# A decoder of two layers on eight cores: kept products moved into a wait, rough scores between two groups of keys, sums over two chunks, and a residual laid in a gap

## The chip, the cores and the metric

The program runs on the eight cores of one Trainium2 chip, one batch entry on each, with no traffic between cores. Each core has TensorE (matrix products into PSUM, eight banks of 512 columns), VectorE, ScalarE, GpSimd (no access to PSUM) and SyncE, which work through their own queues in program order and wait for each other on semaphores. The metric is the device time of the slowest core in microseconds (us), the median of the runs.

## The reference

Per batch entry `x` is 128 rows by 128 columns and the context 120 by 128. Six blocks are added to `x`, each on its normalised rows, all in float32:

```
x = x + linear_attention(norm(x))             # 16 heads of 8
x = x + cross_attention_0(ctx, norm(x))       # 16 heads of 64, queries from x, keys/values from ctx and x
x = x + experts(norm(x))                      # 32 experts, 8 of them weighted per row, and a shared one
x = x + retention(norm(x))                    # 8 heads of 128, half of each head rotated, decay, group norm
x = x + cross_attention_1(ctx, norm(x))       # 8 heads of 64, keys of ctx rotated
x = x + feed_forward(rms_norm(x))             # ternary weights, gelu
```

In a cross attention the keys and values of the context (120 rows) and of `x` (128 rows) stand behind each other; scores, softmax over the 248 keys, weighing of the values, and a projection. The experts' part is `sum_e w[t, e] * (down_e + bd[e]) + shared + bd_s`. In the retention `silu(Q) @ silu(K)^T` is taken over 64 rotated and 64 kept columns of each head.

## The kernel before

The kernel is one straight program per core; every queue's order is the order in which the code writes it. All weights stay in SBUF; their loads are issued at the start and have landed by about 36 us. `keep_warm` gives TensorE products with a tile of ones where it would stand still; `lay` adds a tile into PSUM by a product with the identity. A product in float32 shows as two passes in the profile (so 4 products as x8), one of 128 columns taking 0.112 us from start to start.

**Experts** (TensorE from 44 to 57 us). `hidden(name, j)` multiplies gate and up weights for four pairs of experts, ScalarE applies silu, VectorE multiplies (`hidden` there), `spread(j)` repeats the row weights over the experts' columns, VectorE's `weighted(j)` multiplies them in, `experts_out(j)` adds the group into bank 7. Bank 7 begins with the residual: GpSimd's `biased(2, "bd_s")` adds the shared bias to `res[1]`, and `lay(bank(7), resb[2])` stands between `hidden("wu", 2)` and the turned row weights. `tail` holds 32 rows of weights, 32 rows of zeros and 64 rows of the shared expert; it multiplies `rest` (the biases `bd`, zeros, the shared weights).

**Retention** (60 to 70 us). TensorE makes q and k (rotated quarters, then kept halves) and v. ScalarE applies silu to the kept halves (`re_qks`, `re_kks`); VectorE rotates, ScalarE applies silu to the rotated ones (`re_qrs`, `re_krs`). `four_scores(g)` takes the kept products of four heads, waits for the rotated ones, and takes these. Head 4 and 5 stand in banks 6 and 7, which before hold the rotated keys and the first half of v.

**Second attention** (`cross(1, XATT1)`, 76 to 89 us), 8 heads in two units of four. `queries_keys(g)` makes queries and keys of a group (two products each); ScalarE copies the queries twice (`aq_r` rounded, `aq`), VectorE copies the keys of group 0 twice and of group 1 once (`ak_r`), ScalarE the other copy of group 1 (`ak`). `guard(u)` takes rough scores of a unit from the rounded copies; VectorE takes their row maxima (`maxima(u)`, `nmax`) and spreads them on a diagonal (`diag`). `scores(u)` takes the exact scores, `take_off(u)` subtracts the maxima, ScalarE exponentiates into `p_c` (context) and `p_l` (rows of x). The sums over the keys of unit 0 are taken over `p_s = p_c + p_l` (GpSimd), of unit 1 over `p_t` (VectorE's addition). ScalarE makes the inverse by logarithm and exponential in one buffer each (`ln_sum`, `inverse`), VectorE multiplies it to the weighed values (`o_t`), and `project` closes. TensorE's order there is: both `queries_keys`, `guard(0)`, `values`, `guard(1)`, `scores(0)`, `take_off(0)`, `scores(1)`, `take_off(1)`, `weigh(0)`, `sums(0)`, `sums(1)`, `weigh(1)`, `project`. `guard(1)` waits for `at_k_out` of group 1, the copy `ak`, since it writes the banks in which the second group's queries and keys stood.

Of the kernel before, what the change touches and what calls it, by code (L numbers as in the profile page):

```python
# [32 lines left out]
ACT = mybir.ActivationFunctionType  # L33
# [3 lines left out]
S, D = 128, 128  # L37
# [37 lines left out]

ROWS, NROWS = columns(("g_o0", D), ("b_o0", D), ("bd_s", D), ("gnw", D), ("gnb", D),
                      ("decay", 128), ("cosA", S), ("sinA", S), ("cosX", S2), ("sinX", S2))
# [50 lines left out]
def build_program():  # L128
# [13 lines left out]
    with ctx:  # L142
        def sb(name, shape, dt=F32):
            return ctx.enter_context(nc.sbuf_tensor(name, shape, dt))
# [18 lines left out]
        res = [sb(f"res{i}", [S, D]) for i in range(5)]  # L163
        resb = {i: sb(f"resb{i}", [S, D]) for i in range(1, 4)}
        gk = sb("gk", [128, 3])
# [70 lines left out]
        def bank(i, n=BANK, rows=slice(0, 128)):  # L236
            return psum[rows, i * BANK:i * BANK + n]
# [27 lines left out]
        def unit_no(a, u):  # L265
            return a * UNITS[0] + u
# [63 lines left out]
        def _(pe):  # L330
            mm, tr = nc.tensor.matmul, nc.tensor.transpose

            def one(out, w, m):

                return mm(out, w, m, start=True, stop=True)  # L335

            def keep_warm(columns, b):

                for at in range(0, columns, BANK):
                    n = min(BANK, columns - at)  # L340
                    one(bank(b, n), warm_b[:], wide(warm_b[:], n // S))
# [95 lines left out]
            def cross(a, stage):  # L437
# [5 lines left out]

                def queries_keys(g):
# [7 lines left out]
                    for b, name in ((2, "q"), (3, "k")):  # L452
# [68 lines left out]
                def sums(u):  # L521


                    n = unit_no(a, u)
                    if 0 < u < units - 1:
                        pe.wait_ge(s["at_log"], n)
                    if u < units - 1:
                        pe.wait_ge(s["at_added"], added_no(a, u) + 1)
                        p = p_s
                    else:  # L530
                        pe.wait_ge(s["at_joined"], a + 1)
                        p = p_t
                    for h, half in enumerate(halves):
                        last = one(sums_in(a, u)[half, :], ones_f[:, 0:HD], p[:, 2 * h * S:2 * (h + 1) * S])
                    last.then_inc(s["at_sums"], 1)
# [31 lines left out]

                for g in range(2):
                    queries_keys(g)
                guard(0)  # L570
                values()
# [32 lines left out]
            pe.wait_ge(s["ln_var"], EXPERTS + 1)  # L604
            keep_warm(3 * BANK, 7)
            turn_h(EXPERTS, 0)
# [40 lines left out]
            for j in range(3):  # L647
                hidden("wg", j)
                hidden("wu", j)
            pe.wait_ge(s["bias_ok"], 2)  # L650
            lay(bank(7, D), resb[2][:])
            pe.wait_ge(s["mo_w"], 1)
# [116 lines left out]
        def _(dve):  # L769
# [9 lines left out]
            def add(out, a, b):  # L779
                return V.tensor_tensor(out, a, b, ALU.add)  # L780
# [31 lines left out]
            V.memset(share[:], 1.0 / DFF)  # L812
            V.memset(tail[E:EI, :], 0.0)
            V.memset(half_p[:], 0.5)
# [68 lines left out]
            def cross(a, stage):  # L883
# [40 lines left out]
                keys(0)  # L924
                keys(1, (0,))
                for u in range(units):
# [3 lines left out]
                if a == 0:  # L930
                    ternary(0, "up", (0, 1))
                dve.wait_ge(s["at_probs"], unit_no(a, units - 1) + 1)
                add(p_t[:], p_c[1][:], p_l[1][:]).then_inc(s["at_joined"], 1)
                if a == 0:
                    ternary(0, "up", (2,))
# [151 lines left out]
            link(mul(xn[:], gx[:], row("gnw")))  # L1087
            dve.wait_ge(s["bias_ok"], 3)
            dve.wait_ge(s["gn_rstd"], 1)
# [38 lines left out]
        def _(act):  # L1128
# [77 lines left out]
            def cross(a):  # L1206
# [134 lines left out]
        def _(pool):  # L1341
# [55 lines left out]
            root(EXPERTS)  # L1397
            pool.wait_ge(s["ln_norm"], EXPERTS)
            biased(2, "bd_s")

# [39 lines left out]
def _layout(a):  # L1440
# [20 lines left out]
    for name, key in (("bq", "L0_attn_bq"), ("g_x0", "L0_xattn_g_x"), ("b_x0", "L0_xattn_b_x"), ("g_l0", "L0_xattn_g_l"),  # L1461
# [11 lines left out]
        "bias": np.concatenate([a[k] for k in ("L0_attn_bk", "L0_attn_bv", "L0_ffn_br", "L0_attn_bo")])[None, :],  # L1473
        "rows": pack(ROWS, NROWS, bd_s=repeated(a["L0_ffn_bd_s"]), g_o0=repeated(a["L0_xattn_g_o"]),
                     b_o0=repeated(a["L0_xattn_b_o"]),
# [6 lines left out]
                    wu=a["L0_ffn_Wu"].transpose(1, 0, 2).reshape(D, -1)),  # L1482
        "down": pack(DOWN, NDOWN, rest=np.concatenate([a["L0_ffn_bd"], np.zeros((EI - E, D), f), a["L0_ffn_Wd_s"]]),
                     wd=a["L0_ffn_Wd"].reshape(EPAIRS, 128, D).transpose(1, 0, 2).reshape(128, -1)),
# [25 lines left out]
```

## Time and profile before

| | |
|---|---|
| runs | 103.15, 101.31, 101.05 us; median 101.31 |
| the profiled execution | 100.26 us |
| its span on the slowest core, first to last instruction | 98.7 us |
| spans of the eight cores | 97.5 to 98.7 us |
| busy: TensorE | 91.4 us (93%), filling products with ones among them |
| busy: VectorE, ScalarE, GpSimd | 55.4, 48.9, 21.1 us |

What is not span in the profiled execution, 1.6 us, lies around the first and last instruction. A row of the timeline gives a start, a time, an engine, the line of the kernel, the operation, output and inputs, and how many equal ones were merged; "idle before" is how long the engine stood still ahead of it, and who released it. The end of a product is modelled and overlaps with the next. In the chain of waits "issue" is time in which the engine waited for nothing that the profile shows.

### The profile page before, as it was taken

The page shows a single profiled execution, that of the slowest core. Times are in us where ns is not written, and L with a number is a line of the kernel's source. Part 1 is how long each engine was busy: PE and PEld are TensorE (multiplying, and loading weights), DVE is VectorE, ACT ScalarE, POOL GpSimd, SP SyncE. Part 2 cuts the span into 40 slices and gives each one's busy share as a digit, 9 for nine tenths or more (in the row PEclk, how much of TensorE's full clock was granted, in tenths as well). Part 3 has the DMA queues.
Part 4 walks back from the last instruction along what each step waited for, and adds up shares of the span by engine and source line. Part 5 has one row for each costly group of instructions (what it writes and reads, how often), then busy time and mean ns, then how long its engine had stood idle before and what let it go on. Part 6 is the DMA issues. An engine that isn't in the chain of part 4 may idle for free.

```text
span 98.7 us, 2286 instructions; the slowest of 8 cores (97.5 to 98.7 us)
## 1 busy us (share of the span) xinstructions
PE 91.4 (93%) x729; PEld 67.1 (68%) x729; DVE 55.4 (56%) x171; ACT 48.9 (50%) x108; POOL 21.1 (21%) x32
## 2 busy tenths in 40 slices
PE   4999999999999999979999989999998999799980
PEld 1467595967777759639999937948643876573570
DVE  4366133478848594625969853945463594234241
ACT  0604259853975649689776000398020535680170
POOL 5240023800550600279100021005002103202000
PEclk9999999999999999999999999999999999999999
DMA  0899999999999820000000000000000000000000
GB/s 13 179 273 275 237 305 335 296 357 327 330 354 351 321 120 0 0 7 0 0 3 0 0 0 10 0 0 0 7 0 0 0 0 0 3 3 7 0 0 27
DMA packets 2601, 10.22 MB, mean 104 GB/s; under 512 B 292, under 2 KB 1181, under 8 KB 1949
## 3 DMA queue, kind: packets, MB, share of 16 engines
q1 hardware_dynamic: 2013, 9.20, 29.0%
q10 hardware_dynamic: 576, 0.87, 3.5%
q8 instruction: 6, 0.10, 0.4%
q14 instruction: 6, 0.05, 0.2%
HBM read 10.01 MB, written 0.07 MB: 102 GB/s over the span
## 4 chain that ended last, share of the span: by engine, by line
PE 70%; DVE 11%; issue 8%; ACT 6%; POOL 1%; POOLq 1%; DVEq 1%; ACTq 0%
PE psum L335 37%; PE psum L555 4%; PE psum L517 3%; PE psum L503 3%; PE psum L353 3%; PE psum L359 3%; PE psum L506 2%; PE psum L720 2%; PE psum L486 2%; PE psum L644 2%; PE psum L564 2%; PE psum L365 2%; DVE o_t L783 2%; PE psum L349 1%; PE psum L707 1%
## 5 line engine op out<-in xcount | busy, mean ns | idle before, releaser
L335 PE MATMUL psum<-warm_b 128*128 128x512 bf16 (+1 forms) x66 | 18.8, 416 | 1.7 <-DVE warm_b L808 1.5
L335 PEld LDWEIGHTS psum<-warm_b 128*128 128x128 bf16 x66 | 6.7, 106 | 8.5 <-issue 4.7
L1347 POOL TENSOR_TENSOR rstd<-ag,half_n 128x1 f32<-128x1 f32 x6 | 3.3, 542 | 32.7 <-DVE ag L793 27.1
L1134 ACT ACT_TABLE_LOAD x6 | 7.7, 1283 | 3.1 <-DVE v L823 3.0
L1390 POOL TENSOR_TENSOR p_s<-p_c,p_l 128x512 f32<-128x512 f32 x4 | 5.1, 1279 | 16.0 <-ACT p_l L1228 13.6
L335 PE MATMUL psum<-hT,moe_sb 128*128 128x128 f32 x66 | 8.0, 277 | 0.0
L335 PEld LDWEIGHTS psum<-hT,moe_sb 128*128 128x128 f32 x66 | 7.6, 192 | 0.0
L901 DVE TENSOR_REDUCE nmax<-psum 128x4 f32<-128x992 f32 x6 | 7.1, 1186 | 0.6 <-PE psum L486 0.5
L335 PEld LDWEIGHTS psum<-hT,xat_sb 128*128 128x128 f32 x48 | 5.5, 192 | 1.3 <-issue 1.3
L783 DVE TENSOR_TENSOR arena<-psum,rows_sb 128x512 f32<-128x512 f32 (+1 forms) x7 | 4.0, 609 | 3.7 <-PE psum L707 2.3
L335 PE MATMUL psum<-hT,xat_sb 128*128 128x128 f32 x48 | 5.8, 278 | 0.2 <-DVE hT L1098 0.2
L1306 ACT ACTIVATE arena<-psum 128x512 f32<-128x512 f32 x2 | 1.2, 598 | 9.5 <-PE psum L335 9.5
L1363 POOL TENSOR_TENSOR wv_lo<-xat_sb,wv_hi 128x512 fp32r<-128x512 f32 x3 | 3.8, 1273 | 9.5 <-ACT wv_hi L1175 9.5
L783 DVE TENSOR_TENSOR o_t<-psum,inverse 128x128 f32<-128x128 f32 x12 | 2.9, 285 | 4.8 <-ACT inverse L1240 4.8
L975 DVE SCALAR_TENSOR_TENSOR arena<-psum,con_sb,arena 128x128 f32<-128x128 f32 x16 | 4.7, 343 | 1.4 <-ACT arena L1289 1.4
L555 PE MATMUL psum<-p_c,v_c 120*64 120x128 f32 x48 | 5.0, 281 | 0.3 <-DVE o_t L783 0.2
L503 PE MATMUL psum<-aq,ak 64*120 64x128 f32 x48 | 5.2, 289 | 0.0
L1289 ACT ACTIVATE arena<-psum,con_sb 128x128 f32<-128x128 f32 x16 | 4.5, 362 | 1.2 <-PE psum L335 1.1
L503 PEld LDWEIGHTS psum<-aq,ak 64*120 64x120 f32 x48 | 3.6, 179 | 1.9 <-issue 1.9
L555 PE MATMUL psum<-p_l,v_l 128*64 128x128 f32 x48 | 4.8, 272 | 0.0
L506 PE MATMUL psum<-aq,ak 64*128 64x128 f32 x48 | 4.7, 272 | 0.0
L891 DVE CAST ak_r<-psum 128x512 fp32r<-128x512 f32 (+1 forms) x4 | 2.2, 558 | 4.4 <-PE psum L335 4.3
(231 smaller groups left out, 195.7 us busy)
## 6 DMA issues: line engine op xcount, KB each, us to landing
xat_sb<-xat SPq DMA_DIRECT2D x3, 512.0 KB, 9.5
ret_sb<-ret SPq DMA_DIRECT2D x1, 1536.0 KB, 25.5
xat_sb<-xat SPq DMA_DIRECT2D x1, 1280.0 KB, 16.3
moe_sb<-moe SPq DMA_DIRECT2D x1, 1104.0 KB, 19.2
down_sb<-down SPq DMA_DIRECT2D x1, 1088.0 KB, 22.8
moe_sb<-moe SPq DMA_DIRECT2D x1, 1024.0 KB, 21.6
rows_sb<-rows SPq DMA_DIRECT2D x1, 632.0 KB, 11.8
xat_sb<-xat ACTq DMA_DIRECT2D x1, 512.0 KB, 6.3
```

What stands on the lines that cost most here:

```text
L335: return mm(out, w, m, start=True, stop=True)
L503: mm(bank(b + h, rows=slice(0, S2))[:, i * S:(i + 1) * S], ak[half, p, 0:S2], aq[half, p, :], start=(i == 0), stop=False, skip_group_check ...
L506: mm(bank(b + h)[:, (2 + i) * S:(3 + i) * S], ak[half, p, S2:KEYS], aq[half, p, :], start=False, stop=False, skip_group_check=True)
L555: last = mm(weighed_in(a, u, i)[half, :], v[a][:, 4 * u + 2 * i + h, :], p[u % 2][0:rows_, at:at + S], start=((i == 0 or u == units - 1) a ...
L783: return V.tensor_tensor(out, a, b, ALU.mult)
L901: V.tensor_reduce(out, src, AX_X, ALU.max, negate=True).then_inc(s["at_max"], 1)
L975: V.scalar_tensor_tensor(out=out, in0=up, scalar=b, in1=g, op0=ALU.add, op1=ALU.mult)\
L1134: A(warm[:, at:at + 1], ones_f[0:1, 0:1], func)
L1289: A(si[:, j, i * S:(i + 1) * S], bank(1 + j % 2)[:, i * S:(i + 1) * S], ACT.Silu, bias=vec("bg", 4 * j + i)).then_inc(s["mo_silu"], 1)
L1347: P.tensor_tensor(rstd[:, 0:1], ag[:, 1:2], half_n[:], ALU.pow).then_inc(s["ln_rstd"], 1)
L1363: P.tensor_tensor(wv_lo[:, at], part(tile, table, "v", i * BANK, BANK), wv_hi[:, at].bitcast(F32), ALU.subtract).then_inc(s["wv_lo"], 1)
L1390: P.tensor_tensor(p_s[:], p_c[u % 2][:], p_l[u % 2][:], ALU.add).then_inc(s["at_added"], 1)
```

## The change

Five edits. Line numbers from here on move by up to 20 in the changed kernel.

1. *Kept products.* `four_scores` is split. The kept products of heads 4 and 5 are taken behind those of heads 0 to 3, ahead of the wait for the rotated quarters; those of 6 and 7 where they were.
2. *Rough scores between the groups.* In the second attention `queries_keys` takes the names to do: queries and keys of group 0, queries of group 1, `guard(0)`, keys of group 1. VectorE no longer copies the keys of group 1; ScalarE makes both copies.
3. *Sums.* In the second attention VectorE's addition for the last unit goes; TensorE sums over `p_c` and `p_l`, adding into the same bank.
4. *Residual.* `lay(bank(7), res[1])` takes the place of one of three filling products behind the statistics ahead of the experts. GpSimd's `biased(2, "bd_s")` goes, the waits for it too; `bd_s` becomes a row of `rest`, multiplied by rows of ones in `tail`.
5. *Load.* The row tables lose `bd_s` (128 columns, 64 KB).

```diff
@@ retention, TensorE
-            def four_scores(g):
-                for h in range(4 * g, 4 * g + 4):
+            def kept_scores(heads):
+                for h in heads:
                     head_scores(h, r_kept, halves[h % 2], h // 2, True)
-                pe.wait_ge(s["re_qrs"], 1)
-                pe.wait_ge(s["re_krs"], 1)
+            def rotated_scores(g):
...
-            four_scores(0)
+            kept_scores(range(4))
+            pe.wait_ge(s["re_vs"], 1)
+            pe.wait_ge(s["re_krot"], 2)
+            kept_scores((4, 5))
+            pe.wait_ge(s["re_qrs"], 1)
+            pe.wait_ge(s["re_krs"], 1)
+            rotated_scores(0)
             pe.wait_ge(s["re_vs"], 2)
-            four_scores(1)
+            kept_scores((6, 7))
+            rotated_scores(1)
@@ cross attention, TensorE
-                for g in range(2):
-                    queries_keys(g)
-                guard(0)
+                queries_keys(0)
+                if a == 1:
+                    queries_keys(1, "q")
+                    guard(0)
+                    queries_keys(1, "k")
+                else:
+                    queries_keys(1)
+                    guard(0)
@@ sums(u), TensorE
+                    else:
+                        pe.wait_ge(s["at_probs"], n + 1)
+                        parts = ((p_c[u % 2], S2), (p_l[u % 2], S))
@@ ahead of the experts, TensorE
-            keep_warm(3 * BANK, 7)
+            lay(bank(7, D), res[1][:])
+            keep_warm(2 * BANK, 1)
...
-            pe.wait_ge(s["bias_ok"], 2)
-            lay(bank(7, D), resb[2][:])
@@ cross attention, ScalarE
-                    act.wait_ge(s["at_k_r"], group_no(a, 1) + 1)
+                    act.wait_ge(s["at_k_out"], group_no(a, 0) + 1)
...
-                    A(ak[:, n:2 * n, S2:KEYS], split(bank(5, n * S), n), ACT.Copy).then_inc(s["at_k_out"], 1)
+                    for k, done in ((ak_r, "at_k_r"), (ak, "at_k_out")):
+                        A(k[:, n:2 * n, S2:KEYS], split(bank(5, n * S), n), ACT.Copy).then_inc(s[done], 1)
```

TensorE's queue at the start of the second attention, in brackets the semaphores waited for (`hT,xat_sb` are queries and keys, `ak_r,aq_r` the rough scores, `wv` the values). Before:

```order
L335 MATMUL psum<-hT,xat_sb 128x128 [waits h_ok]
L335 MATMUL psum<-hT,xat_sb 128x128 x7
L486 MATMUL psum<-ak_r,aq_r 128x256 [waits cx_k1_r,at_q_r,at_k_r]
L486 MATMUL psum<-ak_r,aq_r 128x256 x3
L359 MATMUL psum<-wv_lo,h_hi_sb 128x512 [waits h_lo,wv_lo]
```

In the changed kernel:

```order
L335 MATMUL psum<-hT,xat_sb 128x128 [waits h_ok]
L335 MATMUL psum<-hT,xat_sb 128x128 x5
L487 MATMUL psum<-ak_r,aq_r 128x256 [waits cx_k1_r,at_q_r,at_k_r]
L487 MATMUL psum<-ak_r,aq_r 128x256 x3
L335 MATMUL psum<-hT,xat_sb 128x128 x2
L359 MATMUL psum<-wv_lo,h_hi_sb 128x512 [waits h_lo,wv_lo]
L359 MATMUL psum<-wv_hi,h_lo_sb 128x512
L359 MATMUL psum<-wv_hi,h_hi_sb 128x512
L487 MATMUL psum<-ak_r,aq_r 128x256 [waits at_q_out,at_k_out,at_q_r,at_k_r]
```

The rough scores of unit 0, with their wait for the cast keys, stand ahead of the last two products of keys; what follows keeps its order and its waits.

VectorE's queue from the copied keys of group 0 to the last statistics. In the changed kernel:

```order
L910 COPY ak<-psum 128x2x128
L920 TENSOR_REDUCE nmax<-psum 128x4 [waits at_guard]
L802 TENSOR_TENSOR diag<-con_sb,nmax 128x512 [waits at_scores,at_max]
L920 TENSOR_REDUCE nmax<-psum 128x4 [waits at_guard]
L802 TENSOR_TENSOR diag<-con_sb,nmax 128x512 [waits at_scores,at_max]
L802 TENSOR_TENSOR o_t<-psum,inverse 128x128 [waits at_inverse,at_weighed]
L802 TENSOR_TENSOR o_t<-psum,inverse 128x128
L802 TENSOR_TENSOR o_t<-psum,inverse 128x128 [waits at_inverse,at_weighed]
L802 TENSOR_TENSOR o_t<-psum,inverse 128x128 [waits at_weighed]
L1123 BN_STATS st<-psum 128x6 [waits at_out]
L1125 COPY res<-psum 128x128
L1127 BN_AGGR ag<-st 128x2 [waits v_link]
```

Against before, a cast with its wait for `at_k` ahead of the first maxima and the addition `p_t` with its wait for `at_probs` behind the second diagonal are gone, four instructions with the waits. ScalarE's queue there, in the changed kernel:

```order
L1268 ACTIVATE ak_r<-psum 128x2x128 [waits at_k,at_k_out]
L1268 ACTIVATE ak<-psum 128x2x128
L1271 ACTIVATE v_l<-psum 128x512 [waits at_v]
L1246 ACTIVATE p_c<-psum 120x512 [waits at_weighed,at_added,at_scores]
L1247 ACTIVATE p_l<-psum 128x512
L1246 ACTIVATE p_c<-psum 120x512 [waits at_weighed,at_added,at_scores]
L1247 ACTIVATE p_l<-psum 128x512
L1255 ACTIVATE ln_sum<-psum 128x256 [waits at_sums,at_inverse]
L1259 ACTIVATE inverse<-ln_sum 128x256 [waits at_normed,at_log]
```

The first row is new, one instruction more ahead of everything behind it; the two waits ahead of it were two before as well.

## Rows read from the trace of the kernel before

**Rows 1.** The page: granted clock in 40 slices, and the chain's shares by engine

```profile
PEclk9999999999999999999999999999999999999999
PE 70%; DVE 11%; issue 8%; ACT 6%; POOL 1%; POOLq 1%; DVEq 1%; ACTq 0%
```

**Rows 2.** The chain of waits around 10.2 us: start us, us, what

```profile
10.22 0.02 DVEq L859
10.24 0.46 issue
```

**Rows 3.** Line L969, waits of VectorE between 49.9 and 50.35 us: duration ns, first and last

```profile
L969 DVEq EVENT_SEMAPHORE  x1: 21/21/21, 50.3 to 50.3; - x1
```

**Rows 4.** Line L1238, ScalarE's wait ahead of the inverse, 85.45 to 85.8 us

```profile
L1238 ACTq EVENT_SEMAPHORE  x1: 17/17/17, 85.7 to 85.7; - x1
```

**Rows 5.** DMA queues between 88.5 and 89.0 us: packets, MB, share

```profile
q14 instruction: 1, 0.01, 4.5%
```

**Rows 6.** Timeline of TensorE in the second attention: start us, us, line, operation, count

```profile
76.33 2.02 PE L335 MATMUL psum<-hT,xat_sb 128*128 128x128 f32 x16 [0.23 <-DVE hT L1098]
78.28 0.50 PE L486 MATMUL psum<-ak_r,aq_r 64*128 64x256 f32 x4
...
79.72 0.51 PE L486 MATMUL psum<-ak_r,aq_r 64*128 64x256 f32 x4
...
80.68 0.42 PE L506 MATMUL psum<-aq,ak 64*128 64x128 f32 x4
81.03 0.73 PE L517 MATMUL psum<-diag,ones_r 128*128 128x512 f32 x2
...
84.58 0.65 PE L335 MATMUL psum<-p_s,ones_f 128*64 128x256 f32 x4
85.75 0.65 PE L335 MATMUL psum<-p_t,ones_f 128*64 128x256 f32 x4 [0.52 <-DVE p_t L780]
```

**Rows 7.** Timeline of VectorE in the same stretch

```profile
77.56 0.42 DVE L891 CAST ak_r<-psum 128x256 fp32r<-128x256 f32 x1 [1.38 <-PE psum L335]
...
78.89 1.19 DVE L901 TENSOR_REDUCE nmax<-psum 128x4 f32<-128x992 f32 x1
80.19 0.69 DVE L783 TENSOR_TENSOR diag<-con_sb,nmax 128x512 fp32r<-128x512 f32 x1
...
89.30 0.18 DVE L1108 BATCH_NORM_AGGREGATE ag<-st 128x2 f32<-128x6 f32 x1
```

**Rows 8.** Timeline of ScalarE in the same stretch

```profile
77.10 0.38 ACT L1213 ACTIVATE aq_r<-psum 128x256 fp32r<-128x256 f32 x1 [0.52 <-PE psum L335]
77.39 0.38 ACT L1214 ACTIVATE aq<-psum 128x256 f32<-128x256 f32 x1
...
78.97 0.39 ACT L1248 ACTIVATE ak<-psum 128x256 f32<-128x256 f32 x1 [0.32 <-DVE ak_r L891]
...
81.86 0.60 ACT L1227 ACTIVATE p_c<-psum 120x512 f32<-120x512 f32 x1 [1.49 <-PE psum L517]
...
85.39 0.38 ACT L1236 ACTIVATE ln_sum<-psum 128x256 f32<-128x256 f32 x1 [0.57 <-PE psum L335]
...
87.08 0.42 ACT L1240 ACTIVATE inverse<-ln_sum 128x256 f32<-128x256 f32 x1
```

**Rows 9.** Timeline of GpSimd in the same stretch

```profile
83.15 1.29 POOL L1390 TENSOR_TENSOR p_s<-p_c,p_l 128x512 f32<-128x512 f32 x1 [5.97 <-ACT p_l L1228]
```

**Rows 10.** Timeline of TensorE in the retention: kept products of heads 4 to 7, then rotated

```profile
66.96 0.71 PE L696 MATMUL psum<-arena 64*128 64x128 f32 x8
67.61 0.73 PE L707 MATMUL psum<-arena 32*128 32x128 f32 x16
```

**Rows 11.** Experts: the residual's product in the chain, then TensorE's and VectorE's timelines

```profile
49.83 0.22 PE psum L345 x2
...
55.13 1.09 PE L644 MATMUL psum<-down_sb,arena 128*128 128x128 f32 x8
...
54.25 0.69 DVE L783 TENSOR_TENSOR arena<-arena,psum 128x512 f32<-128x512 f32 x1
```

More of the change, by code:

```diff
@@ L74 @@
 BIAS, NBIAS = columns(("bk", D), ("bv", D), ("br", E), ("bo", D))
-ROWS, NROWS = columns(("g_o0", D), ("b_o0", D), ("bd_s", D), ("gnw", D), ("gnb", D),
+ROWS, NROWS = columns(("g_o0", D), ("b_o0", D), ("gnw", D), ("gnb", D),
                       ("decay", 128), ("cosA", S), ("sinA", S), ("cosX", S2), ("sinX", S2))
@@ L163, in build_program @@
         res = [sb(f"res{i}", [S, D]) for i in range(5)]
-        resb = {i: sb(f"resb{i}", [S, D]) for i in range(1, 4)}
+        resb = {i: sb(f"resb{i}", [S, D]) for i in (1, 3)}
         gk = sb("gk", [128, 3])
@@ L442, in cross, with queries_keys @@
                 h_ready(stage)
-                def queries_keys(g):
+                def queries_keys(g, names=("q", "k")):
                     n = PAIRS[a] // 2
@@ L451, in queries_keys @@
                         pe.wait_ge(s["cx_k0_out"], 4)
-                    for b, name in ((2, "q"), (3, "k")):
+                    for name in names:
+                        b = 2 + (name == "k")
                         for i in range(n):
@@ L528, in sums @@
                         pe.wait_ge(s["at_added"], added_no(a, u) + 1)
-                        p = p_s
-                    else:
[L531 to L534, printed above, removed]
+                        parts = ((p_s, S),)
+                    elif a == 0:
+                        pe.wait_ge(s["at_joined"], 1)
+                        parts = ((p_t, S),)
+                    else:
+                        pe.wait_ge(s["at_probs"], n + 1)
+                        parts = ((p_c[u % 2], S2), (p_l[u % 2], S))
+                    for i, (p, rows_) in enumerate(parts):
+                        for h, half in enumerate(halves):
+                            last = mm(sums_in(a, u)[half, :], ones_f[0:rows_, 0:HD],
+                                      p[0:rows_, 2 * h * S:2 * (h + 1) * S], start=(i == 0), stop=(i == len(parts) - 1),
+                                      skip_group_check=True)
                     last.then_inc(s["at_sums"], 1)
@@ L812, in _ @@
             V.memset(share[:], 1.0 / DFF)
-            V.memset(tail[E:EI, :], 0.0)
+            V.memset(tail[E:EI, :], 1.0)
             V.memset(half_p[:], 0.5)
@@ L924, in cross @@
                 keys(0)
-                keys(1, (0,))
+                if a == 0:
+                    keys(1, (0,))
                 for u in range(units):
@@ L931, in cross @@
                     ternary(0, "up", (0, 1))
-                dve.wait_ge(s["at_probs"], unit_no(a, units - 1) + 1)
-                add(p_t[:], p_c[1][:], p_l[1][:]).then_inc(s["at_joined"], 1)
-                if a == 0:
+                    dve.wait_ge(s["at_probs"], units)
+                    add(p_t[:], p_c[1][:], p_l[1][:]).then_inc(s["at_joined"], 1)
                     ternary(0, "up", (2,))
@@ L1087, in _ @@
             link(mul(xn[:], gx[:], row("gnw")))
-            dve.wait_ge(s["bias_ok"], 3)
+            dve.wait_ge(s["bias_ok"], 2)
             dve.wait_ge(s["gn_rstd"], 1)
@@ L1397, in _ @@
             root(EXPERTS)
-            pool.wait_ge(s["ln_norm"], EXPERTS)
-            biased(2, "bd_s")
             for i, name in ((0, "cosX"), (1, "sinX")):
@@ L1473, in _layout @@
         "bias": np.concatenate([a[k] for k in ("L0_attn_bk", "L0_attn_bv", "L0_ffn_br", "L0_attn_bo")])[None, :],
-        "rows": pack(ROWS, NROWS, bd_s=repeated(a["L0_ffn_bd_s"]), g_o0=repeated(a["L0_xattn_g_o"]),
+        "rows": pack(ROWS, NROWS, g_o0=repeated(a["L0_xattn_g_o"]),
                      b_o0=repeated(a["L0_xattn_b_o"]),
@@ L1482, in _layout @@
                     wu=a["L0_ffn_Wu"].transpose(1, 0, 2).reshape(D, -1)),
-        "down": pack(DOWN, NDOWN, rest=np.concatenate([a["L0_ffn_bd"], np.zeros((EI - E, D), f), a["L0_ffn_Wd_s"]]),
+        "down": pack(DOWN, NDOWN, rest=np.concatenate([a["L0_ffn_bd"], np.asarray(a["L0_ffn_bd_s"])[None, :],
+                                                            np.zeros((EI - E - 1, D), f), a["L0_ffn_Wd_s"]]),
                      wd=a["L0_ffn_Wd"].reshape(EPAIRS, 128, D).transpose(1, 0, 2).reshape(128, -1)),
```

## The prediction

> **What bounds the kernel now.** I read the chain of waits first. Its head gives TensorE 70% of the span, VectorE 11%, ScalarE 6% and GpSimd 1%, and 8% is "issue"; the clock row grants TensorE 9 tenths or more of its speed in every slice [rows 1]. Much of TensorE's share is products with a tile of ones that only fill gaps, so the share alone says little: each of the change's places has to be read by what ends last there. For that I read the timelines of the engines over the second attention (76 to 90 us), the retention (66 to 68 us) and the experts (49 to 56 us).
>
> In the second attention two engines run neck and neck. VectorE casts the keys, takes the row maxima of unit 0 from 78.89, builds diag from 80.19 and ends it at 80.88; the subtraction on TensorE starts at 81.03, 0.15 us behind it, which is what a release across these engines costs [rows 6, 7]. TensorE meanwhile does the rough scores of unit 1 from 79.72 and then scores(0), whose last four passes start at 80.68 two by two, 0.112 apart, so that its next product could start at about 80.93 [rows 6]: it is only 0.1 us less late than VectorE. Behind that the chain of unit 0 decides: exponentials on ScalarE from 81.86, p_s on GpSimd from 83.15 to 84.44, its sums on TensorE from 84.58, the logarithm on ScalarE at 85.39, and inverse(1) at 87.08, which has to wait until VectorE has read inverse(0) out of the one buffer [rows 6, 8, 9].
>
> One more thing is in the trace: a queue pauses at fixed places. VectorE's wait for `la_kvsum` (L859) ended at 10.24, the next instruction needed nothing more, and it started 0.46 us later [rows 2]; I leave 0.06 of that to the step itself and call 0.40 the pause. The 128th instruction of VectorE's queue after it (in the program's order, each wait an instruction of its own) is a wait for a silu that ScalarE had long done, and it ends only at 50.3 [rows 3]. The next 128 end at the wait for `at_out`, at 88 us, where nobody sees the pause since the wait is longer; the trace shows an instruction packet landing in that half microsecond [rows 5]. ScalarE has such a place too: it begins ln_sum(0) at 85.39, and the next queue entry, a wait for the first attention's products, ends at 85.7 instead of 85.45 [rows 4, 8]. That one lies under ln_sum's own 0.38 us and costs nothing now.
>
> **The change part by part.**
>
> *Retention.* The products of the kept halves of heads 4 and 5 move into the wait for the rotated quarters, where TensorE has done heads 0 to 3 and stands. Heads 4 to 7 take from 66.96 to 67.61, 0.65 us, of which about 0.2 is the turn from one shape to the other [rows 10]; two of four heads gone saves 0.22 (bounds 0.2 and half, 0.33). The second scores, their decay on VectorE and the chain behind them come that much earlier: **-0.22**.
>
> *Experts.* The residual's product costs 0.22 us on TensorE between two products without a gap [rows 11], and it moves to where one of three filling products stood. But the third group of expert outputs waits for VectorE's weighted(2), which ends at 54.25 + 0.69 = 54.94, and starts at 55.13, about 0.15 to 0.19 behind it [rows 11]. VectorE's work up to there hangs on products ahead of the removed one, so it does not move. I take **-0.03**; the bounds are 0 and -0.22. The addition of `bd_s` on GpSimd, the smaller load and the earlier rotated keys have nobody waiting.
>
> *Keys of the second attention.* TensorE's 16 passes from 76.33 are two queries, two keys, two queries, two keys, 0.5 us for each set of four [rows 6]. Now guard(0) stands ahead of the last set and waits for the first cast of the keys, 77.56 + 0.42 = 77.98 [rows 7]; it starts at 78.13 and not at 78.28, so maxima(0), which was held by the second cast until 78.89 [rows 7], starts at 78.74: 0.15 earlier. The price is behind it. The last keys come after guard(0): 78.13 + 0.34 for the guard's four products (their 0.50 less what the next overlaps) + 0.62 for a set of four passes to its end (three steps of 0.112, 0.28 for the last) = 79.09, against 76.33 + 2.02 = 78.35 before. ScalarE then makes both copies: first at 79.24, second 0.29 later (as two copies stand at 77.10 and 77.39), 0.39 long, done at 79.92 [rows 8]. The one copy before was done at 78.97 + 0.39 = 79.36, and guard(1) began 0.36 behind it [rows 6, 8]. So guard(1) begins at 80.27: 0.55 late. Queued behind it on TensorE are scores(0) and the subtraction of unit 0. With 0.1 of slack, the subtraction starts at 81.48 and not at 81.03: **+0.45** for the chain of unit 0. Unit 1 loses less, since its subtraction was held by VectorE's diag and not by TensorE.
>
> *Sums over two chunks.* VectorE's addition goes, and TensorE takes four products where it took two, 0.65 us from the first start to the last end [rows 6], or about 0.45 more. Before, they started at 85.75 and ended at 86.40. At best they start right behind unit 0's sums, about 0.45 after 84.58, and end at 85.03 + 0.65 + 0.45 = 86.13: 0.27 earlier. But inverse(1) waits for o_t(0), so for unit 0, and not for them: **0**, bounds 0 and -0.27.
>
> *The pauses move.* ScalarE's queue has one instruction more ahead of its place: the pause now falls ahead of ln_sum(0) itself and not behind it. ScalarE's row shows 0.25 (to a tenth of a microsecond), VectorE's 0.40: I take **+0.30**, bounds 0 and 0.40. VectorE's queue has four instructions fewer ahead of its third place (one cast, one addition, two waits): the pause leaves the wait for `at_out` and falls on the fourth instruction behind it, the aggregate of the last statistics, at 89.30 on the chain [rows 7]. Nothing covers it: **+0.40**, bounds 0 and 0.46. A wait just ahead does not hide it: the one that ended at 10.24 was a real one, for TensorE's product, and the pause came behind it all the same [rows 2].
>
> The Trainium skill has a rule on this, in "Runtime: NRT & Kernel Launch", section "Instruction fetch mechanics": instructions are refilled in blocks while others run, and crossing a block costs one tail bump, mostly hidden. By it both terms would be zero. The row of 0.46 us is against it [rows 2].
>
> *Sum.* -0.22 - 0.03 + 0.45 + 0 + 0.30 + 0.40 = +0.90 us, on the profiled execution's 100.26: 101.16. The median shown, 101.31, is 1.05 above that execution; on it the sum gives **102.2 us**, slower by 0.9%. About 2% is what a measurement of this kernel can tell from no change, so I call it within 2%.
>
> **The rivals.**
>
> *The pauses do not move onto the chain* (they are tied to time, or hidden by the waits ahead). For it: at 88 us nothing shows. Against it: 10.24 and 85.7. Then the sum is +0.20: 101.5. It is also the time that the rule of the Trainium skill named above ("Runtime: NRT & Kernel Launch") would give.
>
> *Faster: guard(1) is not late where it matters.* If scores(0) still reaches the subtraction before diag, then maxima(0) 0.15 earlier carries through: -0.22 - 0.03 - 0.15 = -0.40, 100.9. It is decided where guard(1) starts: up to about 79.82 TensorE's slack of 0.1 holds, beyond it not. Against it: the order on TensorE, the second copy on ScalarE.
>
> *Slower: TensorE's clock falls.* TensorE stands 0.4 us ahead of guard(0), 0.7 ahead of guard(1), and about 0.7 in the last normalisation. Against it: it stood 0.52 us ahead of the sums of p_t before [rows 6], and no slice shows a lower grant [rows 1]. If the grant fell to the lower level over the stretch from scores(0) at 80.5 to the subtraction of unit 1, some 2.5 us of products would take twice that: 102.2 + 2.5 = 104.7. Decided by a granted clock under 0.9 in the stretch 78 to 92.
>
> *The two chunks save nothing* is part of the forecast and no rival; if it did save, it could give 0.27 at most.
>
> **How the numbers follow.** Forecast 0.52 (102.2, own range 101.8 to 102.7), pauses hidden 0.24 (101.5), guard not late 0.17 (100.9), clock 0.07 (104.7). The range from 101.1 to 102.9 takes the first two with the pauses' bounds and leaves out the last two. Faster by over 2% needs less than 99.3, which no case reaches: 0.01; slower by over 2% is the clock and a little more: 0.08; within 2%: 0.91.
>
> **What would show it.** In the profile after: the two scores of the last kept heads take about 0.4 and not 0.65; the third expert output group still starts 0.15 behind weighted(2); guard(1) starts about 2.1 us behind guard(0) and not 1.44; the subtraction of unit 0 starts behind scores(0) without a wait for diag; ln_sum(0) starts some 0.45 behind the end of its sums and not 0.16; the last aggregate starts 0.8 behind the start of its statistics and not 0.4. If the last two distances are as before, the pauses were misread and the first rival holds; if guard(1) follows guard(0) within 1.6, the second does.

## The result and the profile after

The changed kernel takes 104.66 us (median of 7 runs) beside 101.07 of the kernel before on the same chip (7 runs): a ratio of 1.036, 95% interval 1.0315 to 1.0404. It is slower, and its time lies outside the predicted range of 101.1 to 102.9.

The page of the changed kernel: the clock row, and the head of the chain of waits, which answer [rows 1].

```profile
PEclk9999859999999999995999999999999999999999
PE 65%; DVE 13%; issue 8%; ACT 5%; DMA 3%; POOL 2%; POOLq 1%; DVEq 1%; ACTq 0%
```

Three of the forty slices (2.58 us each) grant TensorE less than before: the 8 and the 5 beside it lie at 10.3 to 15.5 us, in the linear attention, the single 5 at 46.4 to 49.0 us, in the experts. So the first question is on which cores, and the second is whether that is all. The granted clock and span of some cores of the profiled execution:

```profile
core 0: 103.1 us, clock 0.967
core 1: 100.0 us, clock 1.000
```

Even a core whose clock never fell needs 100.0 us, where the slowest core of the profiled execution before needed 98.7. To see where, I cut each core's span at VectorE's copies into `hT`, one per block. Times in us from the start of one to the start of the next:

| | before | after, clock full | after, core 0 |
|---|---|---|---|
| first attention, output norm, norm ahead of the experts | 27.77 to 27.80 | 28.55 to 28.59 | 28.58 |
| experts | 15.98 to 15.99 | 15.84 to 15.85 | 17.48 |
| retention | 16.22 to 16.23 | 16.00 to 16.01 | 16.00 |
| second attention | 16.34 to 16.36 | 17.72 to 17.83 | 17.82 |

The first three agree within 0.05 us over the cores. In the second attention three of the eight cores of the changed kernel (0, 2 and 3) need 0.09 more, all of it ahead of the rough scores of unit 1; no row shows why, and I go by the other five. The linear attention ahead of the four varies over the cores (8.7 to 10.4), in both kernels. In six of the executions profiled below it takes 11.4 to 13.3 us on one or two cores, and some runs of the kernel before have cores as long (101.2 to 101.6 us at a full clock), so below I read stages where a median holds such runs. The sum of the four is +1.82 us (+0.79 - 0.14 - 0.21 + 1.38), and 1.63 more on a core whose clock falls: 3.45 of the 3.59 between the medians.

**The norm ahead of the experts.** VectorE, GpSimd and TensorE there in the kernel before, on core 6 (start us, us, engine, line, operation):

```profile
42.67 0.34 DVE L804 TENSOR_SCALAR xn<-res,ag,rstd 128x128 f32<-128x128 f32 x1 [0.79 <-POOL rstd L1347]
...
43.16 0.45 POOL L1351 TENSOR_TENSOR resb<-res,rows_sb 128x128 f32<-128x128 f32 x1 [0.60 <-DVE xn L804]
43.57 2.36 POOL L1403 TENSOR_TENSOR kx<-kx,rows_sb 128x480 f32<-128x480 f32 x2
...
43.16 0.30 PE L365 MATMUL psum<-con_sb,xn 128*128 128x128 f32 x1 [0.17 <-DVE xn L804]
```

The timeline of GpSimd, VectorE and TensorE of the changed kernel on core 1:

```profile
41.49 0.54 POOL L1367 TENSOR_TENSOR rstd<-ag,half_n 128x1 f32<-128x1 f32 x1 [1.36 <-DVE ag L812]
41.99 2.35 POOL L1421 TENSOR_TENSOR kx<-kx,rows_sb 128x480 f32<-128x480 f32 x2
...
42.14 1.13 DVE L823 TENSOR_SCALAR xn<-res,ag,rstd 128x128 f32<-128x128 f32 x1 [0.79 <-POOL rstd L1367]
43.82 0.29 DVE L982 COPY hT<-psum 128x128 f32<-128x128 f32 x1 [0.55 <-PE psum L365]
...
43.41 0.30 PE L365 MATMUL psum<-con_sb,xn 128*128 128x128 f32 x1 [0.86 <-DVE xn L823]
...
44.47 5.60 PE L335 MATMUL psum<-hT,moe_sb 128*128 128x128 f32 x48
```

GpSimd's wait for the normalised rows went with the addition of `bd_s`. It now begins `kx` (the rotation of the second attention's context keys) right behind the root, 0.15 us ahead of VectorE's `xn`, and `xn` takes 1.13 us, where it took 0.34. TensorE then stands 0.86 us ahead of turning the rows, where it stood 0.17. The two engines met in the kernel before too, where it cost nothing: `kx` lay beside VectorE's `wn` behind it, which took 0.54 us there and takes 0.19 now, and VectorE waits for a silu soon after it in both. On core 0, where that idle time is 0.85, the 48 gate and up products behind it take 7.23 us and not 5.60, and this window of that core grants about half speed, the lower of the two levels (1.2 of 2.4 GHz):

```profile
45.84 7.23 PE L335 MATMUL psum<-hT,moe_sb 128*128 128x128 f32 x48
```

```profile
46.00:48.00 2.00, 2.00 (x12) 2.00 (x12) 0.78 (x6) 1.86 (x4) 1.05 (x1) 0.51 0.00 0
```

(The number behind the five engines' busy times is the granted clock.) The difference of 7.23 and 5.60 is the 1.63 us.

**The second attention.** Timeline of core 1 from its `hT` at 75.67, answering [rows 6 to 8]: TensorE, VectorE, ScalarE.

```profile
78.03 0.50 PE L487 MATMUL psum<-ak_r,aq_r 64*128 64x256 f32 x4 [0.23 <-DVE ak_r L910]
78.47 0.71 PE L335 MATMUL psum<-hT,xat_sb 128*128 128x128 f32 x4
...
80.35 0.51 PE L487 MATMUL psum<-ak_r,aq_r 64*128 64x256 f32 x4 [0.47 <-ACT ak L1268]
...
81.67 0.73 PE L518 MATMUL psum<-diag,ones_r 128*128 128x512 f32 x2
...
85.20 0.65 PE L539 MATMUL psum<-p_s,ones_f 128*64 128x256 f32 x4
...
79.94 0.69 DVE L802 TENSOR_TENSOR diag<-con_sb,nmax 128x512 fp32r<-128x512 f32 x1
...
89.80 0.30 DVE L1123 BATCH_NORM_STATS2 st<-psum 128x6 f32<-128x128 f32 x1 [0.74 <-PE psum L571]
90.01 0.27 DVE L1125 COPY res<-psum 128x128 f32<-128x128 f32 x1
90.57 0.18 DVE L1127 BATCH_NORM_AGGREGATE ag<-st 128x2 f32<-128x6 f32 x1 [0.28 <-issue]
...
79.33 0.39 ACT L1268 ACTIVATE ak_r<-psum 128x256 fp32r<-128x256 f32 x1 [0.77 <-PE psum L335]
79.61 0.38 ACT L1268 ACTIVATE ak<-psum 128x256 f32<-128x256 f32 x1
...
86.28 0.38 ACT L1255 ACTIVATE ln_sum<-psum 128x256 f32<-128x256 f32 x1 [0.97 <-PE psum L539]
```

The statistics ahead of the last aggregate, in the kernel before:

```profile
88.90 0.30 DVE L1104 BATCH_NORM_STATS2 st<-psum 128x6 f32<-128x128 f32 x1 [0.74 <-PE psum L564]
```

guard(1) comes 2.32 behind guard(0) (1.44 before), and the subtraction of unit 0 (L518) 6.00 behind `hT`, where it was 81.03 - 75.77 = 5.26 (75.77 is the start of `hT` before): 0.74 late. VectorE's diag is done at 80.63, a whole microsecond ahead of it, so TensorE alone holds it. ln_sum(0) starts 1.08 behind the start of its sums (85.39 - 84.58 = 0.81 before), and the aggregate 0.77 behind its statistics (89.30 - 88.90 = 0.40 before).

**Retention and experts.** The split kept products of heads 6 and 7, and weighted(2) with the third group of expert outputs, on core 1, answering [rows 10, 11]:

```profile
67.09 0.49 PE L707 MATMUL psum<-arena 64*128 64x128 f32 x4
67.51 0.73 PE L719 MATMUL psum<-arena 32*128 32x128 f32 x16
...
54.40 0.69 DVE L802 TENSOR_TENSOR arena<-arena,psum 128x512 f32<-128x512 f32 x1
...
55.24 1.12 PE L657 MATMUL psum<-down_sb,arena 128*128 128x128 f32 x8
```

The kept products take 0.42 us and not 0.65, as priced. weighted(2) ends at 55.09 and its products start 0.15 behind it, as said; but weighted(2) itself stands 10.58 behind the experts' `hT`, where it stood 10.68.

### The profile page after: what moved, and what is told of

Its sections match the earlier page's. It is cut to its first block, busy times and chain, and to the rows that moved or that the text cites. A ratio compares the mean times of both kernels' runs of the same rounds, so it can differ in the third digit from the quotient of the medians.

```text
span 103.1 us, 2286 instructions; the slowest of 8 cores (99.2 to 103.1 us)
## 1 busy us (share of the span) xinstructions
PE 92.8 (90%) x732; PEld 69.1 (67%) x732; DVE 54.7 (53%) x169; ACT 49.2 (48%) x109; POOL 20.6 (20%) x31
## 4 chain that ended last, share of the span: by engine, by line
PE 65%; DVE 13%; issue 8%; ACT 5%; DMA 3%; POOL 2%; POOLq 1%; DVEq 1%; ACTq 0%
PE psum L335 34%; PE psum L562 4%; PE psum L518 3%; PE psum L504 3%; DMA x_sb<-x 3%; PE psum L507 2%; PE psum L487 2%; PE psum L739 2%; PE psum L657 2%; PE psum L353 2%; PE psum L571 2%; PE psum L365 2%; POOL rstd L1367 2%; PE psum L359 2%; DVE o_t L802 2%
## 5 line engine op out<-in xcount | busy, mean ns | idle before, releaser
L335 PE MATMUL psum<-warm_b 128*128 128x512 bf16 (+1 forms) x65 | 17.6, 400 | 2.1 <-DVE warm_b L827 1.5
L335 PE MATMUL psum<-hT,moe_sb 128*128 128x128 f32 x66 | 9.6, 312 | 0.0
L335 PEld LDWEIGHTS psum<-hT,moe_sb 128*128 128x128 f32 x66 | 9.2, 226 | 0.0
L802 DVE TENSOR_TENSOR diag<-con_sb,nmax 128x512 fp32r<-128x512 f32 x6 | 4.2, 692 | 0.6
```

The costliest lines, as they stand in the source:

```text
L802: return V.tensor_tensor(out, a, b, ALU.mult)
```

## The experiments

Theory from the two traces: three separate costs. GpSimd and VectorE collide in the norm (+0.79), TensorE's clock falls behind the long gap that this makes (+1.63 on a core that it meets), and the second attention pays for the guards' order (0.74) and for two moved pauses (0.28 and 0.37). Rivals are named with each run. The table collects the stages that the runs show; where two numbers stand, the second is that of the cores of the profiled execution whose clock fell in the experts.

| kernel | to the experts' hT | experts | retention | second attention | ratio to before, interval |
|---|---|---|---|---|---|
| before | 27.79 | 15.98 | 16.22 | 16.35 | |
| after | 28.58 | 15.84; 17.48 (1 core) | 16.01 | 17.73 | 1.036, 1.032 to 1.040 |
| wait_back | 27.80 | 15.83 | 16.01 | 17.73 | none |
| bias_later | 28.58 | 15.98; 17.60 (3 cores) | 16.23 | 16.36 | 1.019, 1.016 to 1.023 |
| more_ones | 28.58 | 15.83 | 16.01 | 17.74 | 1.015, 1.011 to 1.019 |
| fewer_ones | 27.80 | 15.98; 17.61 (4 cores) | 16.22 | 16.35 | 1.006, 1.000 to 1.012 |
| kx_pieces | 27.82 | 15.83 | 16.01 | 17.73 | 1.011, 1.007 to 1.015 |
| keys_as_before | 28.58 | 15.83; 17.46 (2 cores) | 16.01 | 16.53 | 1.015, 1.005 to 1.025 |
| wait_pads | 27.80 | 15.85 | 16.01 | 17.08 | 1.004, 0.999 to 1.009 |
| one_wait_more | 27.80 | 15.98 | 16.23 | 16.59 | 0.996, 0.991 to 1.000 |
| best | 27.80 | 15.76 | 16.01 | 16.36 | 0.990, 0.985 to 0.995 |

### wait_back: GpSimd's wait alone

```diff
             root(EXPERTS)
+            pool.wait_ge(s["ln_norm"], EXPERTS)
             for i, name in ((0, "cosX"), (1, "sinX")):
```

> The changed kernel, with GpSimd's wait for the normalised rows ahead of the experts put back in front of its first multiplication kx (the addition of bd_s stays out). Collision theory: VectorE's xn took 1.13 us because GpSimd multiplied kx beside it; with the wait xn takes 0.35, the way from the queries' hT to the experts' hT goes from 28.57 back to 27.8, TensorE's gap is short again and no core's granted clock falls in the experts: 104.66 - 0.79 - 1.6 = 102.3. Rival (the filling product that went is what lets the clock fall, not the longer gap): xn 0.35, but a core still at a mean clock of 0.967, about 103.9. Rival (xn slow for a reason of its own): 104.7.

Core 0's timeline of VectorE and GpSimd:

```profile
42.57 0.34 DVE L823 TENSOR_SCALAR xn<-res,ag,rstd 128x128 f32<-128x128 f32 x1 [0.79 <-POOL rstd L1367]
...
43.12 2.35 POOL L1422 TENSOR_TENSOR kx<-kx,rows_sb 128x480 f32<-128x480 f32 x2 [0.66 <-DVE xn L823]
```

`xn` is back at 0.34 us, the stage at 27.76 to 27.82 on all cores, the experts at 15.82 to 15.83. One wait takes away 0.79 us and the fall of the clock, with two filling products as in the changed kernel; the missing third one is not the cause. Its four runs took 102.09, 103.86, 103.91 and 104.25 us, where 102.3 was expected; in the profiled one, 103.86, the linear attention took 12.08 on one core.

### bias_later: the collision without the rest of the change

```diff
-            pool.wait_ge(s["ln_norm"], EXPERTS)
-            biased(2, "bd_s")
...
+            pool.wait_ge(s["ln_norm"], EXPERTS)
+            biased(2, "bd_s")
             root(RETENTION)
```

> The kernel before, all its work kept; only GpSimd's addition of bd_s with its wait for the normalised rows is moved behind the multiplications kx and their sum, so that kx begins right behind the root. Collision theory: xn 1.13 us instead of 0.34, the way to the experts' hT 0.79 longer, so 101.07 + 0.8 = 101.9 if TensorE's clock stays with three filling products, and 101.9 + 1.6 = 103.5 if the longer gap alone lets it fall on a core. Rival (xn slow for another reason): xn 0.34, 101.1.

On core 2 of this version of the kernel before:

```profile
43.15 1.13 DVE L804 TENSOR_SCALAR xn<-res,ag,rstd 128x128 f32<-128x128 f32 x1 [0.79 <-POOL rstd L1347]
...
43.01 2.35 POOL L1401 TENSOR_TENSOR kx<-kx,rows_sb 128x480 f32<-128x480 f32 x2
...
44.43 0.30 PE L365 MATMUL psum<-con_sb,xn 128*128 128x128 f32 x1 [0.95 <-DVE xn L804]
```

The same 1.13 and the same 28.58, from nothing but the order of GpSimd's queue. TensorE, with all three filling products, stands 0.95, and on cores 2, 5 and 7 the experts take 1.60 to 1.63 more. So both costs come from the order on GpSimd. The profiled execution took 103.20 us, where 103.5 was expected for a core whose clock falls.

### more_ones and fewer_ones: the clock apart from the collision

The filling products ahead of the experts' `hT`, in the changed kernel:

```diff
-            keep_warm(2 * BANK, 1)
+            keep_warm(4 * BANK + 256, 1)
```

and in the kernel before:

```diff
-            keep_warm(3 * BANK, 7)
+            keep_warm(BANK // 2, 7)
```

> The changed kernel with four and a half filling products instead of two ahead of the experts' hT; GpSimd's wait stays out. If the idle time of TensorE there is what lets its clock fall: xn still 1.13, stage still 28.57, but every core at a clock of 0.99 or more, 104.66 - 1.6 = 103.1. If the fall comes from elsewhere: a core at 0.967 and 104.7 as the changed kernel.

> The kernel before, all its work kept, with half a filling product ahead of the experts' hT instead of three; GpSimd still waits for the normalised rows, so nothing runs beside xn. If the idle time of TensorE alone lets its clock fall there: xn 0.345 and the way to the experts' hT 27.8 as before, TensorE about 0.9 idle ahead of turning the rows, and on some of the eight cores the experts 17.6 instead of 15.98 at a mean clock of 0.96, so 102.7 to 103.3. If it takes GpSimd's and VectorE's collision to lower the clock: 15.98 on every core and 101.3.

more_ones, core 1 (VectorE, TensorE):

```profile
43.21 1.14 DVE L823 TENSOR_SCALAR xn<-res,ag,rstd 128x128 f32<-128x128 f32 x1 [0.79 <-POOL rstd L1367]
...
44.49 0.30 PE L365 MATMUL psum<-con_sb,xn 128*128 128x128 f32 x1 [0.32 <-DVE xn L823]
```

fewer_ones, core 3 (VectorE, TensorE), and a window of that core:

```profile
42.98 0.35 DVE L804 TENSOR_SCALAR xn<-res,ag,rstd 128x128 f32<-128x128 f32 x1 [0.79 <-POOL rstd L1347]
...
43.47 0.30 PE L365 MATMUL psum<-con_sb,xn 128*128 128x128 f32 x1 [0.70 <-DVE xn L804]
```

```profile
46.00:48.00 2.00, 2.00 (x12) 2.00 (x11) 0.44 (x3) 1.49 (x6) 1.44 (x2) 0.50 0.00 0
```

With the collision and 0.32 us idle no core's experts are long; without the collision and 0.70 us idle four cores' are, by the same 1.63. So it is TensorE's idle time ahead of the products, not the collision, behind which the grant falls, and it meets some cores of an execution and not others; why these, no run shows. More products with ones brought the changed kernel from 1.036 to 1.015 of the time before (102.74 us as median, beside 103.1 expected); fewer brought the kernel before to 102.66, at the lower end of the 102.7 to 103.3 expected.

### kx_pieces: what the collision is

```diff
-                P.tensor_tensor(kx[2 + i][:], kx[i][:], wide(row(name), PAIRS[1]), ALU.mult)
+                for p in range(PAIRS[1]):
+                    P.tensor_tensor(kx[2 + i][:, p, :], kx[i][:, p, :], row(name), ALU.mult)
```

> The changed kernel with GpSimd's two multiplications kx each cut into four of 120 columns; no wait is put back. If the one engine holds a port for the whole of an instruction and the other waits for it: xn waits for one piece of about 0.3 at most and takes 0.4 to 0.7 instead of 1.13, the way to the experts' hT 28.0 to 28.3 instead of 28.57. If the two engines share a rate: xn 1.1 as before and 28.57. If xn is slow for the number of instructions on GpSimd: longer than 1.13.

Core 0, VectorE and GpSimd:

```profile
42.92 0.37 DVE L823 TENSOR_SCALAR xn<-res,ag,rstd 128x128 f32<-128x128 f32 x1 [0.79 <-POOL rstd L1367]
...
42.77 3.21 POOL L1422 TENSOR_TENSOR kx<-kx,rows_sb 128x120 f32<-128x120 f32 x8
```

GpSimd is as busy beside `xn` as before, even longer in sum (3.21 against 2.35), and `xn` takes 0.37 instead of 1.13, less than the 0.4 to 0.7 expected. What VectorE pays for is the one GpSimd instruction that had begun, not a share of a rate: in both kernels `xn` ends 0.08 behind the GpSimd instruction that began ahead of it, of 1.20 us in the changed kernel and of 0.44 here. The stage is 27.82 without any wait, and the clock stays.

### keys_as_before: the order of the guards

The changed kernel with edit 2 undone (its lines of the diff backwards, on TensorE, VectorE and ScalarE).

> The changed kernel with its edit of the second attention's keys undone: both groups of queries and keys ahead of guard(0), VectorE copies the second group's rounded keys, ScalarE the other copy. By the prediction's term guard(1) comes 0.55 earlier and take_off(0) 0.45, by the trace after 0.73 and 0.72; ScalarE's queue has one instruction fewer ahead of ln_sum(0), so that its pause lies behind it again: another 0.30. VectorE's pause stays behind the wait for the projection, 0.37. The stage from the hT of the second attention to that of the feed forward: 17.8 - 0.75 = 17.05 by the prediction's size, 17.8 - 1.02 = 16.8 by the trace. Time 103.6 to 103.9 with the rest unchanged. If the pauses are not tied to the count of instructions, only the first: 17.1 to 17.35.

Core 0, TensorE's guard(1) and subtraction, then VectorE; its `hT` stands at 75.61:

```profile
79.55 0.50 PE L487 MATMUL psum<-ak_r,aq_r 64*128 64x256 f32 x4
...
80.87 0.74 PE L518 MATMUL psum<-diag,ones_r 128*128 128x512 f32 x2
...
88.73 0.30 DVE L1117 BATCH_NORM_STATS2 st<-psum 128x6 f32<-128x128 f32 x1 [0.74 <-PE psum L571]
89.11 0.29 DVE L1119 COPY res<-psum 128x128 f32<-128x128 f32 x1
89.32 0.17 DVE L1121 BATCH_NORM_AGGREGATE ag<-st 128x2 f32<-128x6 f32 x1
```

The second attention takes 16.53: 1.20 less than the changed kernel, more than the 0.75 to 1.02 expected. The subtraction is back at 5.26 behind `hT` (-0.74) and ScalarE's pause is off ln_sum(0) (-0.28). The last 0.18 I had not seen: VectorE's queue has two instructions more, so its pause now stands ahead of the copy `res` (0.38 behind the statistics instead of 0.21), where it lies half under the statistics, and the aggregate is 0.59 behind them and not 0.77.

### wait_pads and one_wait_more: the pauses by themselves

wait_pads is the changed kernel with the wait of wait_back and waits that are long satisfied when the engine comes to them; one_wait_more is the kernel before with a single one.

VectorE ahead of `o_t` and ScalarE behind `ak` in wait_pads:

```diff
+                    for _ in range(4):
+                        dve.wait_ge(s["at_guard"], unit_no(a, units - 1) + 1)
                 normalise(units - 2)
...
+                    for _ in range(2):
+                        act.wait_ge(s["at_k"], group_no(a, 1) + 1)
                 for i in range(units // 2):
```

VectorE ahead of `kv_b` in one_wait_more:

```diff
+            dve.wait_ge(s["groups_in"], 16)
             dve.wait_ge(s["la_kvsum"], 1)
```

> The changed kernel with GpSimd's wait for the normalised rows back in front of kx, and with waits that are long satisfied laid into two queues of the second attention where the engines stand: four on VectorE ahead of its first product o_t, two on ScalarE behind its copies of the keys. By the pauses of the prediction VectorE's falls into the wait for the projection again and ScalarE's into the wait for the sums of unit 0, so that the stage from the hT of the second attention to that of the feed forward goes from 17.73 to 17.73 - 0.37 - 0.30 = 17.06, the last aggregate starts 0.41 behind its statistics and ln_sum(0) 0.12 behind its wait. If the pauses are not tied to the count of instructions in the queue: 17.73, or a little more by the six waits. Time about 102.0 against 102.7.

> The kernel before, all its work kept, with one more wait (long satisfied) on VectorE ahead of its wait for la_kvsum. By the pauses that are tied to the count: kv_b starts 0.06 behind the end of that wait and not 0.46, so the linear attention gains 0.40; and in the second attention the pause leaves the wait for the projection and falls on the last product o_t, which starts 0.25 to 0.40 later, so that the stage from the second attention's hT to the feed forward's takes 16.6 to 16.75 and not 16.35. If they are tied to time, or to these waits: 0.46 and 16.35 as before. Time 101.1 to 101.4, about the same either way.

wait_pads, core 1 (ScalarE, VectorE):

```profile
85.15 0.38 ACT L1258 ACTIVATE ln_sum<-psum 128x256 f32<-128x256 f32 x1 [0.68 <-PE psum L539]
...
88.67 0.30 DVE L1126 BATCH_NORM_STATS2 st<-psum 128x6 f32<-128x128 f32 x1 [0.74 <-PE psum L571]
...
89.07 0.18 DVE L1130 BATCH_NORM_AGGREGATE ag<-st 128x2 f32<-128x6 f32 x1
```

`kv_b` on core 0 of the kernel before, and then one_wait_more, core 0 (VectorE in the linear attention, with two pieces of the chain of waits ahead of `kv_b`, and at the end of the second attention):

```profile
10.20 0.29 DVE L860 TENSOR_SCALAR kv_b<-lin_sb,psum 128x128 f32<-128x128 f32 x1 [0.52 <-PE psum L335]
```

```profile
9.04 0.47 issue
9.51 0.02 DVEq L860
...
9.58 0.29 DVE L861 TENSOR_SCALAR kv_b<-lin_sb,psum 128x128 f32<-128x128 f32 x1 [0.31 <-PE psum L335]
...
86.56 0.29 DVE L783 TENSOR_TENSOR o_t<-psum,inverse 128x128 f32<-128x128 f32 x1 [0.74 <-ACT inverse L1241]
87.02 0.29 DVE L783 TENSOR_TENSOR o_t<-psum,inverse 128x128 f32<-128x128 f32 x1 [0.17 <-issue]
```

Six waits more make the second attention 0.65 shorter (17.08, expected 17.06): ln_sum(0) stands idle 0.68 and not 0.97, the aggregate comes 0.40 behind its statistics and not 0.77. One wait more moves the pause from `kv_b`, where it was 0.46 [rows 2], into the wait for `la_kvsum`, but on this core it lasts longer than the wait: 0.47 pass between the added wait and the end of this one, at 9.53. `kv_b` starts 0.31 behind the modelled end of its product, where it was 0.52 on the same core before. On the cores whose product takes 0.64 us and not 0.46, it starts 0.11 behind it, also against 0.52. So the gain is 0.21 to 0.41, where 0.40 was expected. In the second attention it lays the pause between the last two products `o_t`, 0.46 apart where they were 0.21, and that stage grows by 0.24 (16.59, expected 16.6 to 16.75). One and the same instruction gains at one place and loses at the other, where a count of instructions says so. Pauses tied to time or to particular waits are out.

### best: what is worth keeping

The changed kernel with the wait of wait_back, the order of keys_as_before, and two satisfied waits on VectorE: one ahead of `la_kvsum`, one ahead of the first `o_t` of the second attention.

> The changed kernel with GpSimd's wait back in front of kx, the second attention's keys and guards in the order of before, and two satisfied waits on VectorE: one ahead of its wait for la_kvsum, one ahead of its first product o_t in the second attention. What stays of the change: the kept products, the residual in the gap, the sums over two chunks. Against the kernel before: linear attention -0.40 (pause into a wait), experts -0.13, retention -0.21, second attention 0 (16.35), the way to the experts' hT 27.8 as before: -0.74, so 100.3 to 100.7 where before is 101.1 to 101.4. If the pauses are not tied to the count, the gain is 0.34 - 0.18 = 0.16.

Core 0, VectorE:

```profile
9.90 0.29 DVE L875 TENSOR_SCALAR kv_b<-lin_sb,psum 128x128 f32<-128x128 f32 x1 [0.30 <-PE psum L335]
```

100.34 us as median of 12 runs, beside 101.59 of 35 runs of the kernel before: a ratio of 0.990, 0.985 to 0.995. It is about 1% faster than the kernel before, by what the stages say: retention -0.21, experts -0.22 (-0.13 was expected), linear attention -0.21 to -0.41 as in one_wait_more, the rest as before.

## Why the prediction was wrong

It said +0.90 us; without the clock the four stages give +1.82, with it 3.45. Of the 0.92 between the first two, 0.79 is a term put at nothing, 0.29 a term sized too small, and the experts gave 0.11 back, the pauses 0.05; the clock comes on top. By its own steps:

- **Retention, -0.22: right.** The stage is 0.21 shorter in every kernel that has the edit, and the last kept products take 0.42.
- **Experts, -0.03: too small, -0.14.** The third group did start 0.15 behind weighted(2). The step that failed is that VectorE's work up to there hangs on products ahead of the removed one. weighted(0) hangs on the spread row weights, which stand behind it. weighted(0) starts 7.94 behind the experts' `hT` before and 7.71 in best, 0.23 earlier, the whole length of the residual's product; in the changed kernel, 7.85, VectorE's pause in the experts [rows 3] kept 0.14 of it.
- **"The addition of `bd_s` on GpSimd, the smaller load and the earlier rotated keys have nobody waiting", 0: this is the step that failed.** True of those who wait, and beside the point: removing the addition removed GpSimd's wait, and what that wait kept apart was `xn` and `kx`. It cost 0.79 (wait_back, bias_later) and, through TensorE's gap, 1.63 on the cores whose clock fell (fewer_ones, more_ones). I asked who waits for the removed work, and not what starts earlier and beside whom.
- **Keys and guards, +0.45: right in mechanism, 0.74 in size.** guard(1) was 0.73 late and not 0.55: the first of the last four passes started 0.44 and not 0.34 behind guard(0) (the product behind guard(0) had started 0.43 behind it before, at 78.71), they took 0.71 and not 0.62. And the slack of 0.1 did not exist: guard(1) to the subtraction is 1.32 in the changed kernel, and 1.32 in keys_as_before (1.31 before) with diag just done. So TensorE was at least as late as diag already, and I had taken a modelled spacing for its end.
- **Sums over two chunks, 0: right.** best has them and its second attention takes 16.36 against 16.35. ln_sum(1) starts 0.19 earlier in it, 10.60 behind `hT` and not 10.79, but inverse(1) does not.
- **ScalarE's pause onto ln_sum(0), +0.30, and VectorE's onto the aggregate, +0.40: right**, 0.28 and 0.37, and moved at will in wait_pads, one_wait_more and keys_as_before. The rival that they are hidden is out. The Trainium skill's page "Runtime: NRT & Kernel Launch" calls the crossing of a block mostly hidden ("Instruction fetch mechanics"). If the pauses are such crossings, for which the count of queue entries and the instruction packet of [rows 5] speak, the runs decide against it where the engine has nothing else to wait for, and for it where the crossing falls into a long enough wait.
- **The rival of the clock** had the right engine and the wrong place. I looked for gaps in the second attention, where no slice shows a fall; it fell behind a gap that I thought unchanged. That its 104.7 lies beside the measured 104.66 is luck: it added 2.5 us of slow products in the second attention, and none is there; the time is made up of the collision, the guards' order, the pauses and 1.63 us in the experts.

On the collision the Trainium skill, "SBUF — State Buffer", section "Who interferes with whom", states that GpSimd has only the port pair that VectorE uses as its second, that it is an exclusive lock held for a whole instruction, and that the instruction issued second blocks; a tensor_scalar on VectorE in its two-port mode is among those that need it. The trace agrees: 1.13 us beside a GpSimd instruction of 1.2, 0.37 beside one of 0.4, 0.34 with none; in which mode `xn` ran, no row shows. By the same section a VectorE instruction with at most one input in SBUF, outside those modes, does not contend; the copy from PSUM into `hT` takes 0.29 beside `kx`, as it does elsewhere.

## What to carry to other kernels

When an edit takes work off an engine, write down which wait goes with it, what the engine starts earlier, and what runs on VectorE then: a wait that nobody needs for its data can be what keeps two engines apart. Price the idle time that a delay makes on TensorE as well, since behind 0.7 to 0.95 us the grant fell on some cores of these runs, and the slowest core sets the time. And count the instructions, waits too, ahead of the tight places of VectorE's and ScalarE's queues: a satisfied wait laid where the engine stands moves a pause of 0.3 to 0.4 us into a wait, and what that gains depends on how long this wait lasts.

## What was not expected of the hardware

- `xn`, 128x128 in float32 from SBUF to SBUF, takes 0.34 us alone and 1.13 us when a GpSimd multiplication of 128x480 began 0.15 us ahead of it. Cutting it and the one behind it into four each costs GpSimd 0.86 us in sum and gives VectorE all but 0.03 back.
- The fall of the grant behind that gap either comes or does not come on a core, with a price of 1.60 to 1.64 us in the experts, on one to four of the eight cores of the profiled executions.
- VectorE's pauses can be moved by single waits: 0.21 to 0.41 us gained at one place and 0.24 lost at another, by one instruction that does nothing.
